# A fused attention and feed-forward layer: the order of TensorE's products and projections, and who empties keys and queries

## The chip, the cores and the metric

The kernel runs on one core of a Trainium2 chip. The metric is the time of one execution in device microseconds (us), the median of several runs.

## The reference, cut to what matters

```
x: (8, 512, 128) fp32, 16 heads of 8 columns
xn = layernorm(x)
q = heads(ct_q @ Wu_q + b) + heads(rope(ct_q @ Wq_r + b)),  ct_q = xn @ Wd_q + b
k = heads(ct_kv @ Wu_k + b) + heads(rope(xn @ Wk_r + b)),   ct_kv = xn @ Wd_kv + b
v = heads(ct_kv @ Wu_v + b)
attn = softmax(q k^T / 12) v @ Wo + b
xr, xk = mu * xn + (1 - mu) * (xn shifted by one token)
ffn = sigmoid(xr @ W_r) * (square(relu(xk @ W_k)) @ W_v)
out = x + attn + ffn
```

## The kernel before, in words

Everything is written out by hand for each engine, with semaphores between them. There are 8 batches; a batch has 4 units of 4 heads, and a unit has 8 steps, so a batch has `SPB` = 32 steps and the kernel `ALL` = 256. Below, "step 5 of a batch" is t modulo 32, "step 5 of a unit" t modulo 8. All engines run the same loop over t, each with its own `step(t)`, and stay together only by their waits.

The weights are first folded (down times up projection) on the chip, so that keys, queries and values each come from one matmul on the transposed, normalised x (`xT`). The rotation of rope touches the rows `turned`, which are multiplied by `trig`, swapped by two DMAs (`swap`), added (`sum_rotated`), and spread by two DMAs to `rot`; keys and queries add `rot`. Each of `qk` is then split on GpSimd into three bf16 parts (`split_qk`, `split_rest`), which twelve DMAs on the SP queue stack into `k_stack` and `q_stack` (`stack`), two per step. A seventh row of the stack carries minus the row maximum, so that the exponential needs no subtraction.

In step t TensorE does: scores for the exponential of head group 0 (L556), two score tiles for the row maxima of step t + 15 (`LEAD`, L545), scores for the exponential of group 1, then at odd t the product of probabilities and values for one key tile (`probs_values`, L565, 8 instructions), then, if due, a transposition of the maxima and one of nine projections. The four score matmuls use 64 rows of the array each, head groups 0 and 1 in different halves. VectorE reduces the two score tiles to row maxima (L835), ScalarE takes the two exponentials (L712) and empties the products (L719, at step 2 of a unit). At t < 0 only maxima and projections run.

PSUM has eight banks: four that ScalarE empties (`ps_exp`: exponentials, maxima, and the projections in `ACT_JOBS`), three that VectorE empties (`ps_max`: score tiles, and `turn`, `k`, `q` of `DVE_JOBS`), and one for the products. `turns()` numbers the jobs of either group in the order of the code; a job takes bank number modulo 4 or 3, and TensorE waits (`act_free`, `dve_free`) until the job 4 or 3 before it has been taken.

The table `AT` says at which step, counted from a batch's own first step, each job of that batch is due. Modulo 32 the projections stand at: vals 6, ffn_r 10, xT 12, ffn_k 16, turn 18, ffn_v 22, out 24, k 26, q 30; all even, products at all odd steps. Statistics of x are at 5 and 6 on VectorE, the gather of the finished sums at 6 (SP, L339 and L340), their reciprocal at 9 (VectorE, L819), spreading at 12 (SP), the multiplication `normalise` at 15 (GpSimd, L1021). The maxima of a unit are split on GpSimd at step 1 (`split_max`, L939 to L947) and transposed on TensorE at step 4 (`transpose_max`, L525), behind the product order of that step; SP writes them into the stack from step 4.

Before the loop stands a hand-made first batch: weights and columns arrive (`fold_in` waits for both), then `fold_q`, `fold_kv`, `fold_biases`, `transpose_x(0)` (L467), `turn(0)` (L473), keys and queries, values, ffn_r, ffn_k. VectorE converts turn, keys and queries with L798 and L812 (for batch 0: L798, L804):

```
vec.scalar_tensor_tensor(turned, bank, b_fold[:, TURN], trig, ALU.add, ALU.mult)   # L798
vec.scalar_tensor_tensor(qk[:, i, :], bank, b_fold[:, bias], rot[:, i, :], ALU.add, ALU.add)   # L812
```

Of the kernel before, what the change touches and what calls it, by code (L numbers as in the profile page):

```python
# [12 lines left out]
P = 128  # L13
# [3 lines left out]
DL = 64  # L17
# [9 lines left out]
FIRST = -28  # L27
# [19 lines left out]
IDENT, DOWN_T, UP, UP_RV, K_ROPE, Q_TURN, K_TURN, SELECT = range(8)  # L47
# [20 lines left out]
def due(job, t):  # L68

    n, off = divmod(t - AT[job], SPB)  # L70
    first = 0 if AT[job] >= -LEAD else 1
    return n if off == 0 and first <= n < B else None
# [8 lines left out]
ACT_JOBS = ("xT", "vals", "ffn_r", "ffn_k", "ffn_v", "out")  # L81
DVE_JOBS = ("turn", "k", "q")


def turns():

    act, dve = {}, {}
    for job in ("fold_q", "fold_kv", "xT", "vals", "ffn_r", "ffn_k"):
# [3 lines left out]
    for t in range(FIRST, ALL):  # L92
        if t >= 0:
            for g in range(2):
                act["exp", t, g] = len(act)
        unit = unit_before(t, -4)
        if unit is not None:
            act["max", unit] = len(act)
        for job in ACT_JOBS:
            n = due(job, t)  # L100
            if n is not None:
                act[job, n] = len(act)
        if 0 <= t + LEAD < ALL:
            for g in (1, 0):
                dve["scores", t + LEAD, g] = len(dve)
        for job in DVE_JOBS:
            n = due(job, t)
            if n is not None:
                dve[job, n] = len(dve)
# [10 lines left out]
def build(nc, x, w_fold_dram, w_late_dram, cols_dram, row_o_dram, trig_dram, ident_dram, ones_dram, zeros_dram, w_tail_dram,  # L120
# [4 lines left out]
    with ExitStack() as ctx:  # L125
# [78 lines left out]
        fold_in = sem("fold_in")  # L204
        trig_in = sem("trig_in")
# [24 lines left out]
        swap_landed = sem("swap_landed")  # L230
        rotated_ready = sem("rotated_ready")
        rot_landed = sem("rot_landed")
        rot_cleared = sem("rot_cleared")
        part1_ready = sem("part1_ready")
# [49 lines left out]
        def _(sp):  # L284
# [11 lines left out]
            def swap(n):  # L296
                sp.wait_ge(dve_taken, DVE_TURN["turn", n] + 1)
# [8 lines left out]
            def spread_rotated(n):  # L306
# [3 lines left out]
                else:  # L310
                    sp.wait_ge(dve_taken, DVE_TURN["q", n - 1] + 1)
# [90 lines left out]
            sp.dma_start(w_fold[:, :, :], w_fold_dram).then_inc(fold_in, DMA)  # L402
            sp.dma_start(cols[:, 0:OMU_R], cols_dram).then_inc(fold_in, DMA)
# [11 lines left out]
            for r in (0, 2, 5, 1, 3, 4):  # L415
                stack_part(sp, 0, r, "k")
# [7 lines left out]
        def _(pe):  # L424
# [19 lines left out]
            def fold_kv():  # L444
                bank, high = act_bank("fold_kv", 0), slice(DL, P)
                k, v = bank[:, 0:P], bank[:, P:2 * P]
                mm(k, w_fold[high, DOWN_T, :], w_fold[high, UP, :], start=True, stop=False)
                mm(k, w_fold[:, IDENT, :], w_fold[:, K_ROPE, :], start=False, stop=True)
                mm(v, w_fold[high, DOWN_T, :], w_fold[high, UP_RV, :], start=True,
# [717 lines left out]
```

## Time and profile before

| | us |
|---|---|
| runs | 437.44, 438.44, 437.46; median 437.46 |
| profiled execution | 436.28 |
| its span | 434.5 |
| busy TensorE / VectorE / ScalarE / GpSimd | 389.1 / 359.3 / 320.0 / 227.6 |
| mean granted TensorE clock | 0.95 of full |

The span runs from the first to the last instruction; the execution's time has 1.78 us around it. Busy times of TensorE are modelled from pipelined matmuls, so its share is not its peak. The clock is at 1.0 except in the fill (from about 30 to 59 us) and at the end.

### The profile page before, as it was taken

What the parts mean: (1) busy time and instruction counts of PE and PEld (TensorE: products, weight loads), DVE (VectorE), ACT (ScalarE), POOL (GpSimd) and SP (SyncE); (2) the same over time, 40 slices, a digit from 0 to 9 for tenths busy, and PEclk for the clock granted to TensorE, in tenths of its full rate; (3) what the DMA queues carried; (4) which work ended last, traced back from release to release, by engine and by line L of the source; (5) the groups of instructions that cost most, each with busy time, mean ns of one, the idle gap of its engine ahead of it and who ended that gap; (6) DMA issues with size and microseconds to landing.
All of it is one profiled execution on the core that took longest, in us unless ns stands there. A gap on an engine that the chain in (4) does not pass through costs nothing.

```text
span 434.5 us, 7584 instructions
## 1 busy us (share of the span) xinstructions
PE 389.1 (90%) x2472; PEld 119.7 (28%) x2472; DVE 359.3 (83%) x639; ACT 320.0 (74%) x630; POOL 227.6 (52%) x363
## 2 busy tenths in 40 slices
PE   5739999999899999999899999999999989988973
PEld 4312122222323223322223232322232222222213
DVE  2447899999898998999798999899899989999114
ACT  1220078888788888888788888888888888988960
POOL 4662566457645765566656765476556534400200
PEclk9965579999999999999999999999999999999995
DMA  8250132014520452125311451045211541111021
GB/s 237 48 122 14 39 81 85 30 35 124 124 71 19 115 162 69 39 78 142 101 55 59 124 143 55 15 125 152 69 41 52 143 119 35 54 51 58 30 71 44
DMA packets 38204, 35.07 MB, mean 81 GB/s; under 512 B 10420, under 2 KB 31156, under 8 KB 37940
## 3 DMA queue, kind: packets, MB, share of 16 engines
q1 hardware_dynamic: 37300, 33.79, 27.8%
q10 hardware_dynamic: 864, 0.79, 0.9%
q8 instruction: 20, 0.33, 0.3%
q14 instruction: 20, 0.16, 0.1%
HBM read 9.53 MB, written 10.48 MB: 46 GB/s over the span
## 4 chain that ended last, share of the span: by engine, by line
PE 50%; DVE 23%; issue 7%; DMA 7%; SPq 7%; ACT 3%; POOL 2%; POOLq 0%; ACTq 0%
PE ps_pv L565 18%; DVE neg_max L835 17%; PE ps_max L545 11%; PE ps_exp L556 9%; SPq L281 6%; DMA den<-pv_spill 5%; PE ps_exp L499 4%; DVE qk L812 2%; ACT probs L712 2%; PE ps_exp L514 2%; DVE turned L798 1%; PE ps_exp L467 1%; SPq L339 1%; PE ps_max L473 1%; DVE rden_c L819 1%
## 5 line engine op out<-in xcount | busy, mean ns | idle before, releaser
L835 DVE TENSOR_REDUCE neg_max<-ps_max 128x1 f32<-128x512 f32 x512 | 319.3, 682 | 25.6 <-PE ps_max L545 23.4
L712 ACT ACTIVATE probs<-ps_exp 128x512 f32<-128x512 f32 x512 | 275.1, 607 | 48.4 <-PE ps_exp L556 47.9
L545 PE MATMUL ps_max<-k_stack,q_stack 64*128 64x512 bf16 x512 | 170.0, 399 | 21.1 <-DVE neg_max L835 16.5
L556 PE MATMUL ps_exp<-q_stack,k_stack 64*128 64x512 bf16 x512 | 161.4, 386 | 0.5 <-ACT probs L712 0.2
L565 PE MATMUL ps_pv<-probs,vals 128*32 128x512 f32 x1024 | 136.7, 606 | 1.0 <-ACT probs L712 0.6
L556 PEld LDWEIGHTS ps_exp<-q_stack,k_stack 64*128 64x128 bf16 x512 | 36.1, 93 | 139.2 <-ACT probs L712 103.7
L545 PEld LDWEIGHTS ps_max<-k_stack,q_stack 64*128 64x128 bf16 x512 | 36.3, 94 | 71.6 <-DVE neg_max L835 63.7
L1021 POOL TENSOR_TENSOR attnT<-num,rden 128x512 f32<-128x512 f32 x7 | 8.9, 1266 | 40.6 <-DMA rden<-rden_spill 40.6
L565 PEld LDWEIGHTS ps_pv<-probs,vals 128*32 128x32 f32 x1024 | 20.2, 108 | 35.5 <-issue 21.2
L939 POOL TENSOR_TENSOR max_cols<-neg_max,zeros 128x16 bf16<-128x16 f32 x32 | 7.0, 219 | 41.9 <-DVE neg_max L835 41.9
L819 DVE RECIPROCAL rden_c<-den 128x64 f32<-128x64 f32 (+1 forms) x8 | 4.4, 551 | 25.1 <-DMA den<-pv_spill 25.1
L719 ACT ACTIVATE pv<-ps_pv 128x512 f32<-128x512 f32 x32 | 19.2, 600 | 5.3 <-PE ps_pv L565 5.3
L929 POOL TENSOR_SCALAR xn<-x_in,mean_var,rstd 128x128 f32<-128x128 f32 x28 | 21.8, 791 | 0.8
L923 POOL TENSOR_TENSOR rstd<-var_eps,half 128x4 f32<-128x4 f32 x8 | 8.3, 1032 | 26.4 <-DVE var_eps L792 26.4
L954 POOL TENSOR_TENSOR rotated<-turned,swapped 128x512 f32<-128x512 f32 x7 | 8.9, 1268 | 19.2 <-DMA swapped<-turned 19.2
L1003 POOL TENSOR_TENSOR gated<-gate,gated 128x512 f32<-128x512 f32 x8 | 10.2, 1275 | 15.5 <-ACT gated L699 15.5
L959 POOL TENSOR_SCALAR parts<-qk 128x512 bf16<-128x512 f32 x14 | 8.6, 617 | 17.0 <-DVE qk L812 16.5
L970 POOL TENSOR_TENSOR parts<-rest,parts 128x512 bf16<-128x512 f32 x14 | 16.2, 1157 | 1.2
L962 POOL TENSOR_TENSOR rest<-qk,parts 128x512 f32<-128x512 f32 x14 | 16.2, 1154 | 1.2
L679 ACT ACTIVATE max_rows<-ps_exp 128x128 bf16<-128x128 bf16 x32 | 9.2, 289 | 8.1 <-PE ps_exp L525 8.1
L993 POOL TENSOR_TENSOR x_bias<-x_in,row_sum 128x128 f32<-128x128 f32 x32 | 13.5, 452 | 0.0
L699 ACT ACTIVATE gated<-ps_exp 128x512 f32<-128x512 f32 x8 | 4.8, 597 | 11.4 <-PE ps_exp L499 11.4
(110 smaller groups left out, 346.5 us busy)
## 6 DMA issues: line engine op xcount, KB each, us to landing
pv_spill<-pv SPq DMA_DIRECT2D x31, 256.0 KB, 2.1
k_stack<-parts SPq DMA_DIRECT2D x48, 128.0 KB, 2.5
q_stack<-parts SPq DMA_DIRECT2D x42, 128.0 KB, 2.5
x_in<-x_dram SPq DMA_DIRECT2D x8, 256.0 KB, 2.9
out_dram<-y SPq DMA_DIRECT2D x8, 256.0 KB, 2.4
num<-pv_spill SPq DMA_DIRECT2D x7, 256.0 KB
rden<-rden_spill SPq DMA_DIRECT2D x7, 256.0 KB
q_stack<-zeros_dram SPq DMA_DIRECT2D x10, 128.0 KB, 3.5
```

The costliest lines, as they stand in the source:

```text
L281: engine.dma_start(stack_rows(to[n % 2], r), parts[:, part, i, :]).then_inc(stacked[name], DMA)
L499: last_mm = mm(tok(bank)[:, t, :], lhs[:, t * P:(t + 1) * P], w, start=True, stop=True)
L545: mm(dve_bank("scores", m, g)[:, :], q_stack[b % 2][at, pair, qt * P:(qt + 1) * P], k_stack[b % 2][at, pair, :], start=True, stop=True).th ...
L556: mm(act_bank("exp", t, g)[:, :], k_stack[b % 2][at, pair, kt * P:(kt + 1) * P], q_stack[b % 2][at, pair, :], start=True, stop=True).then_ ...
L565: last_mm = mm(ps_pv[VW * j:VW * (j + 1), :], vals[b % 2][:, kt, HPU * u + j, :], probs[:, 2 * kt + j // 2, j % 2, :], start=kt == 0, stop ...
L712: activation(probs[:, t % STEPS, g, :], act_bank("exp", t, g)[:, :], ACT.Exp, scale=SCALE).then_inc(act_taken, 1)
L719: activation(pv[unit % 2][:, :], ps_pv[:, :], ACT.Copy).then_inc(pv_taken, 1)
L835: vec.tensor_reduce(neg_max[unit % 2][:, g, c // T, c % T:c % T + 1], dve_bank("scores", m, g)[:, :], AX_X, ALU.max, negate=True).then_inc ...
L929: last_op = gp.tensor_scalar(xn[:, t, :], x_in[n % 2][:, t, :], mean_var[:, t, 0:1], rstd[:, t:t + 1], ALU.subtract, ALU.mult)
L962: gp.tensor_tensor(rest[:, name, :], qk[:, name, :], parts[:, 0, name, :], ALU.subtract).then_inc(rest_ready, 1)
L970: gp.tensor_tensor(parts[:, 2, name, :], rest[:, name, :], parts[:, 1, name, :], ALU.subtract).then_inc(part2_ready, 1)
L993: last_op = gp.tensor_tensor(x_bias[:, t, :], x_in[n % 2][:, t, :], row_sum[:, :], ALU.add)
```

## The change

Projections and products get other steps. Products of a unit are at steps 1, 3, 6, 7 instead of 1, 3, 5, 7. Modulo 32 the projections are now at: q 0, vals 2, ffn_r 10, xT 13, ffn_k 16, turn 18, ffn_v 21, out 24, k 29. At steps 5 and 6 of a unit (`MIDDLE`) product and projection are issued between the two score tiles of the step, and ScalarE takes the projection between its two exponentials; elsewhere they stay behind the scores. The maxima are transposed at step 3 of a unit, ahead of the product. Turn, keys and queries of batches 1 to 7 go to ScalarE's banks; ScalarE adds the bias, and GpSimd multiplies by `trig` and adds `rot` in operations of their own. Statistics stand at steps 0 and 2, stacking at 4 to 9, mix_r at 16 (was 4), mix_k at 20 (was 11). The first batch keeps VectorE's conversions; its weights come in two DMAs, its columns on ScalarE's queue, x is transposed between the folds; its ffn_v stands at step 5.

```diff
-FIRST = -28
+FIRST = -33
-IDENT, DOWN_T, UP, UP_RV, K_ROPE, Q_TURN, K_TURN, SELECT = range(8)
+IDENT, DOWN_T, UP, UP_RV, Q_TURN, K_TURN, K_ROPE, SELECT = range(8)
+EARLY = 6
 AT = {
-    "load_x": -68, "stats": -59, "aggregate": -58, "rstd": -58, "xn": -56, "xT": -52, "turn": -46, "swap": -45,
-    "sum": -42, "rot": -41, "k": -38, "split_k": -37, "rest_k": -35, "q": -34, "split_q": -33, "rest_q": -31,
-    "stack": -31, "zero": -25, "mix_r": -28, "vals": -26, "ffn_r": -22, "mix_k": -21, "ffn_k": -16, "square": -15,
-    "residual": -13, "ffn_v": -10, "base": -6,
-    "gated": -9, "gather": 38, "invert": 41, "spread": 44, "normalise": 47, "out": 56, "sum_y": 57, "store": 58,
+    "load_x": -72, "stats": -64, "aggregate": -62, "rstd": -60, "xn": -58, "xT": -51, "mix_r": -48, "turn": -46,
+    "trig": -45, "mix_k": -44, "swap": -43, "sum": -40, "rot": -39, "k": -35, "split_k": -34,
+    "rest_k": -32, "q": -32, "split_q": -30, "vals": -30, "rest_q": -28, "stack": -28, "ffn_r": -22, "residual": -20, "zero": -20,
+    "ffn_k": -16, "square": -14, "ffn_v": -11, "gated": -10, "base": -6,
+    "gather": 38, "invert": 41, "spread": 44, "normalise": 47, "out": 56, "sum_y": 58, "store": 59,
 }
+FIRST_AT = {"residual": -16, "square": -14, "ffn_v": 5, "gated": 6, "base": 8,
+            "gather": 38, "invert": 41, "spread": 44, "normalise": 47, "out": 56, "sum_y": 58, "store": 59}
+PRODUCT_AT = (3, 6, 7, 9)
+MIDDLE = (5, 6)
...
-            sp.dma_start(w_fold[:, :, :], w_fold_dram).then_inc(fold_in, DMA)
-            sp.dma_start(cols[:, 0:OMU_R], cols_dram).then_inc(fold_in, DMA)
+            sp.dma_start(w_fold[:, 0:EARLY, :], w_fold_dram[:, 0:EARLY, :]).then_inc(fold_in, DMA)
...
             def step(t):
                 m = t + LEAD if 0 <= t + LEAD < ALL else None
+                middle = t % STEPS in MIDDLE
                 if t >= 0:
                     scores_for_exp(t, 0)
                 if m is not None:
-                    scores_for_max(m)
+                    scores_for_max(m, 1)
+                if middle:
+                    if product(t) is not None:
+                        probs_values(*product(t))
+                    projections(t)
+                if m is not None:
+                    scores_for_max(m, 0)
                 if t >= 0:
                     scores_for_exp(t, 1)
-                if t > STEPS and t % STEPS == 1:
-                    probs_values(t // STEPS - 1, T - 1)
-                elif t > 1 and t % 2 == 1:
-                    probs_values(t // STEPS, (t % STEPS - 3) // 2)
-                unit = unit_before(t, -4)
+                unit = unit_before(t, -5)
                 if unit is not None:
                     transpose_max(unit)
+                if not middle:
+                    if product(t) is not None:
+                        probs_values(*product(t))
+                    projections(t)
...
-            pe.wait_ge(fold_in, 2 * DMA)
+            pe.wait_ge(fold_in, DMA)
             fold_q()
-            fold_kv()
+            transpose_x(0)
+            pe.wait_ge(fold_rest_in, DMA)
+            fold_k()
+            pe.wait_ge(cols_in, DMA)
             fold_biases()
-            transpose_x(0)
-            pe.wait_ge(act_taken, ACT_TURN["fold_kv", 0] + 1)
-            turn(0)
+            first_turn()
+            pe.wait_ge(act_taken, ACT_TURN["fold_k", 0] + 1)
             first_keys_queries()
+            fold_v()
+            pe.wait_ge(act_taken, ACT_TURN["fold_v", 0] + 1)
             values(0)
...
+            def take_turn(n):
+                filled("turn", n)
+                if n > 1:
+                    act.wait_ge(rotated_ready, n - 1)
+                activation(turned[:, :], act_bank("turn", n)[:, :], ACT.Identity,
+                           bias=b_fold[:, TURN:TURN + 1]).then_inc(act_taken, 1)
+
+            def take_keys_queries(name, n):
+                filled(name, n)
+                i, bias = (0, BIAS_K) if name == "k" else (1, BIAS_Q)
+                act.wait_ge(rest_ready, 2 * n - 1 + i)
+                activation(qk[:, i, :], act_bank(name, n)[:, :], ACT.Identity,
+                           bias=b_fold[:, bias:bias + 1]).then_inc(act_taken, 1)
...
+            act.dma_start(w_fold[:, EARLY:, :], w_fold_dram[:, EARLY:, :]).then_inc(fold_rest_in, DMA)
+            act.dma_start(cols[:, 0:OMU_R], cols_dram).then_inc(cols_in, DMA)
...
+            def turn_rows(n):
+                pool.wait_ge(act_taken, ACT_TURN["turn", n] + 1)
+                gp.tensor_tensor(turned[:, :], turned[:, :], trig[:, :], ALU.mult).then_inc(turned_ready, 1)
+
             def split_qk(n, name):
-                pool.wait_ge(dve_taken, DVE_TURN["kq"[name], n] + 1)
+                pool.wait_ge(act_taken, ACT_TURN["kq"[name], n] + 1)
+                pool.wait_ge(rot_landed, 2 * DMA * n)
+                gp.tensor_tensor(qk[:, name, :], qk[:, name, :], rot[:, name, :], ALU.add).then_inc(summed_ready, 1)
+                pool.wait_ge(summed_ready, 2 * (n - 1) + name + 1)
                 pool.wait_ge(stacked["kq"[name]], len(Q_PART) * DMA * n)
```

## Rows read from the trace of the kernel before

**Rows 1.** The page, part 1: busy us (share of the span) xinstructions.

```profile
PE 389.1 (90%) x2472; PEld 119.7 (28%) x2472; DVE 359.3 (83%) x639; ACT 320.0 (74%) x630; POOL 227.6 (52%) x363
```

**Rows 2.** Windows: stretch, length, busy us by engine (xcount), granted clock, DMA share, GB/s.

```profile
30.30:54.05 23.75, 22.34 (x47) 5.76 (x46) 18.71 (x31) 1.47 (x3) 10.08 (x16) 0.50 0.09 25
54.05:78.36 24.31, 23.60 (x149) 6.60 (x146) 22.61 (x45) 19.64 (x39) 14.60 (x23) 0.88 0.27 74
78.36:359.65 281.29, 266.12 (x1813) 78.36 (x1813) 259.24 (x454) 236.79 (x467) 170.16 (x269) 1.00 0.31 87
...
401.58:419.74 18.16, 16.46 (x111) 4.31 (x108) 1.71 (x3) 17.53 (x36) 3.37 (x6) 1.00 0.20 63
```

**Rows 3.** The chain that ended last: start us, us, what.

```profile
78.36 1.05 PE ps_exp L514 x2
...
359.65 1.05 PE ps_exp L514 x2
```

**Rows 4.** Timeline of VectorE: start us, us, engine line op out<-in xcount [idle before <-releaser].

```profile
242.50 8.75 DVE L835 TENSOR_REDUCE neg_max<-ps_max 128x1 f32<-128x512 f32 x14
...
251.17 0.86 DVE L781 BATCH_NORM_STATS2 stats<-x_in 128x6 f32<-128x128 f32 x4
...
253.13 0.37 DVE L789 BATCH_NORM_AGGREGATE mean_var<-stats 128x2 f32<-128x6 f32 x4
...
258.13 0.55 DVE L819 RECIPROCAL rden_c<-den 128x64 f32<-128x64 f32 x1 [0.84 <-DMA den<-pv_spill]
...
373.99 20.16 DVE L835 TENSOR_REDUCE neg_max<-ps_max 128x1 f32<-128x512 f32 x32 [0.18 <-PE ps_max L545]
```

**Rows 5.** Timeline of TensorE, a projection step and a product step.

```profile
228.70 1.16 PE L499 MATMUL ps_exp<-w_late,relu_sq 128*128 128x128 f32 x8
229.79 0.39 PE L556 MATMUL ps_exp<-q_stack,k_stack 64*128 64x512 bf16 x1
...
230.32 1.07 PE L565 MATMUL ps_pv<-probs,vals 128*32 128x512 f32 x8
231.32 0.39 PE L556 MATMUL ps_exp<-q_stack,k_stack 64*128 64x512 bf16 x1
```

**Rows 6.** Timeline of GpSimd and TensorE: reciprocals, maxima, transpositions.

```profile
219.70 1.27 POOL L1021 TENSOR_TENSOR attnT<-num,rden 128x512 f32<-128x512 f32 x1 [5.64 <-DMA rden<-rden_spill]
...
222.10 0.22 POOL L947 TENSOR_TENSOR max_cols<-max_rest,max_cols 128x16 bf16<-128x16 f32 x1
...
226.18 0.23 PE L525 MATMUL ps_exp<-ident_bf,max_cols 128*128 128x128 bf16 x1
226.34 0.39 PE L556 MATMUL ps_exp<-q_stack,k_stack 64*128 64x512 bf16 x1
...
261.21 0.61 PE L467 MATMUL ps_exp<-w_fold,xn 128*128 128x128 f32 x4
```

**Rows 7.** Timeline of TensorE around a step with neither product nor projection.

```profile
242.26 1.06 PE L565 MATMUL ps_pv<-probs,vals 128*32 128x512 f32 x8
...
244.47 0.39 PE L545 MATMUL ps_max<-k_stack,q_stack 64*128 64x512 bf16 x1 [0.24 <-DVE neg_max L835]
...
244.78 1.07 PE L565 MATMUL ps_pv<-probs,vals 128*32 128x512 f32 x8
```

**Rows 8.** Groups: line engine op names shapes xcount | busy us, mean ns | idle before.

```profile
L954 POOL TENSOR_TENSOR rotated<-turned,swapped 128x512 f32<-128x512 f32 x7 | 8.9, 1268 | 19.2 <-DMA swapped<-turned 19.2
...
L812 DVE SCALAR_TENSOR_TENSOR qk<-ps_max,b_fold,rot 128x512 f32<-128x512 f32 x14 | 10.5, 750 | 1.9 <-PE ps_max L483 1.0 <-PE ps_max L478 1.0
...
L663 ACT ACTIVATE xT<-ps_exp 128x512 f32<-128x512 f32 x8 | 4.9, 612 | 4.8 <-PE ps_exp L467 4.6 <-POOL mixed_k L982 0.2
...
L976 POOL TENSOR_SCALAR mix_a_r<-xT,cols 128x512 f32<-128x512 f32 x8 | 5.5, 693 | 3.1 <-DVE cols L882 3.1
```

**Rows 9.** Timeline of TensorE at the start.

```profile
5.01 0.79 PE L438 MATMUL ps_exp<-w_fold 64*128 64x128 f32 x2 [5.01 <-DMA cols<-cols_dram]
...
29.25 1.09 PE L467 MATMUL ps_exp<-w_fold,xn 128*128 128x128 f32 x4 [6.81 <-POOL xn L929]
```

More of the change, by code:

```diff
@@ L68, in due, with product @@
 def due(job, t):
+    if FIRST_AT.get(job) == t:
+        return 0
     n, off = divmod(t - AT[job], SPB)
-    first = 0 if AT[job] >= -LEAD else 1
-    return n if off == 0 and first <= n < B else None
+    return n if off == 0 and 1 <= n < B else None
+PRODUCT_AT = (3, 6, 7, 9)
+MIDDLE = (5, 6)
+def product(t):
+    for kt, at in enumerate(PRODUCT_AT):
+        unit = unit_before(t, at)
+        if unit is not None:
+            return unit, kt
+    return None
 def unit_before(t, off):
@@ L78, in unit_before @@
     return u if left == 0 and 0 <= u < B * UNITS else None
-ACT_JOBS = ("xT", "vals", "ffn_r", "ffn_k", "ffn_v", "out")
-DVE_JOBS = ("turn", "k", "q")
+PROJECTIONS = ("xT", "turn", "k", "q", "vals", "ffn_r", "ffn_k", "ffn_v", "out")
 def turns():
     act, dve = {}, {}
-    for job in ("fold_q", "fold_kv", "xT", "vals", "ffn_r", "ffn_k"):
+    for job in ("fold_q", "xT", "fold_k", "fold_v", "vals", "ffn_r", "ffn_k"):
         act[job, 0] = len(act)
@@ L92, in turns @@
     for t in range(FIRST, ALL):
+        jobs = [(job, due(job, t)) for job in PROJECTIONS if due(job, t) is not None]
+        middle = t % STEPS in MIDDLE
         if t >= 0:
-            for g in range(2):
-                act["exp", t, g] = len(act)
-        unit = unit_before(t, -4)
+            act["exp", t, 0] = len(act)
+        for job in jobs if middle else ():
+            act[job] = len(act)
+        if t >= 0:
+            act["exp", t, 1] = len(act)
+        unit = unit_before(t, -5)
         if unit is not None:
             act["max", unit] = len(act)
[L99 to L102, printed above, removed]
+        for job in () if middle else jobs:
+            act[job] = len(act)
         if 0 <= t + LEAD < ALL:
@@ L586, in step @@
                     transpose_x(n)
+                n = due("turn", t)
+                if n is not None:
+                    turn(n)
+                n = due("k", t)
+                if n is not None:
+                    keys(n)
+                n = due("q", t)
+                if n is not None:
+                    queries(n)
                 n = due("vals", t)
@@ L732, in step @@
                     take_xT(n)
+                n = due("turn", t)
+                if n is not None:
+                    take_turn(n)
+                for name in "kq":
+                    n = due(name, t)
+                    if n is not None:
+                        take_keys_queries(name, n)
                 n = due("vals", t)
@@ L747, in step, with take_folded @@
                     take_out(n)
[L749 to L752 removed]
+            def step(t):
+                middle = t % STEPS in MIDDLE
+                unit = unit_before(t, STEPS + 2)
+                if unit is not None:
+                    take_pv(unit)
+                if t >= 0:
+                    softmax_exp(t, 0)
+                if middle:
+                    projections(t)
+                if t >= 0:
+                    softmax_exp(t, 1)
+                unit = unit_before(t, -5)
+                if unit is not None:
+                    take_max(unit)
+                if not middle:
+                    projections(t)
+            def take_folded(job, first, blocks):
+                filled(job, 0)
+                activation(folded[:, first:first + blocks, :].rearrange("p k c -> p (k c)"),
+                           act_bank(job, 0)[:, 0:blocks * P], ACT.Copy).then_inc(act_taken, 1)
+            act.dma_start(w_fold[:, EARLY:, :], w_fold_dram[:, EARLY:, :]).then_inc(fold_rest_in, DMA)
+            act.dma_start(cols[:, 0:OMU_R], cols_dram).then_inc(cols_in, DMA)
+            take_folded("fold_q", F_Q, 2)
             act.wait_ge(edge_filled, 1)
             take_xT(0)
+            take_folded("fold_k", F_K, 1)
+            take_folded("fold_v", F_V, 1)
             for name in range(2):
```

162 lines of the change are left out of this document (71 added, 91 removed).

## The prediction, made before the change was run

> **What bounds the kernel now.** I read the busy line first [rows 1]: TensorE 90%, VectorE 83%, ScalarE 74%, GpSimd 52%. No engine is full, so the order of the work matters. Then the stretches [rows 2]: the fill before the first exponential (30.3 to 54.05 us, at half clock), a first batch, six steady batches and a last batch that runs out at 419.7. The same matmul returns at 78.36 and 359.65 us, once a batch [rows 3]: (359.65 - 78.36) / 6 = 46.88 us for 32 steps. VectorE's 64 row maxima of a batch follow each other at 20.16 / 32 = 0.63 us when nothing holds them [rows 4], 40.3 us.
>
> Now one step on TensorE [rows 5]: two pairs of score matmuls take 0.53 us (229.79 to 230.32), a projection in tokens 1.09 more (228.70 to 229.79), a product 1.00 (230.32 to 231.32). A step is "free" if it has neither. A projection of 512 columns takes 1.05 [rows 3], the transposition of x 0.6, that of the maxima 0.16 (226.18 to 226.34) [rows 6]. A batch holds 32 x 0.53 + 16 x 1.00 + 4 x 1.09 + 4 x 1.05 + 0.6 + 4 x 0.16 = 42.8 us of TensorE. Measured are 46.88, so TensorE waits 4.1 us per batch. Where: after a free step. Product to product with a free step between is 2.52 us (242.26 to 244.78) [rows 7], which is four reductions, against 2 x 0.53 + 1.00 = 2.06 of TensorE. The row that ends the wait says VectorE: the fourth score of the two steps needs the bank of the first, as there are only three, and the product stands behind it in the queue. Seven free steps (0, 2, 4, 8, 14, 20, 28) by 0.46 are 3.2 us; the reciprocal at step 9, for which VectorE first waits 0.84 us on a transfer and then works 0.55 [rows 4], brings the rest.
>
> **The change, part by part.**
>
> *VectorE loses 21 conversions* (14 as in [rows 8], 0.75 each, and 7 for turn of the same form), about 0.67 apiece in the chain, 2.0 us per batch. *ScalarE gains them.* The same tile taken by ScalarE took 0.61 [rows 8]: 1.8 us per batch, on 236.79 / 6 = 39.5 busy of 46.88 [rows 2]. 41.3 us stay under the new period, and it costs nothing as long as TensorE or VectorE needs more. The Trainium skill (ScalarE: Activation LUTs, Rules for kernel authors) speaks against this: additions belong on VectorE. The trace disagrees for this tile, fp32 out of PSUM, with 0.61 against 0.75. By that page's formula for a bias read from a column, 280 + 0.833 x 512 ns, an estimate is 0.71 a piece; the batch would come to 41.6 us of ScalarE, with the same end.
>
> *GpSimd gains* 3 operations of 1.27 [rows 8] per batch, 3.8 us on 170.16 / 6 = 28.4 [rows 2]. They lie on the way of keys and queries, which are stacked at steps 4 to 9 and needed at step 17. No cost in the middle; the tight place is steps 15 to 19, a rival below. *SP* issues the 12 stack transfers three steps later, so the gather of step 6 is no longer behind all of them. I take the 0.84 us stall as gone; bounds 0 and 0.84, and the reciprocal's own 0.55 stays.
>
> *The order.* Products are now at steps 1, 3, 6 and 7 of a unit, projections at steps 0, 2 and 5; free are 4, 5, 8, 12, 20, 26 and 28, again seven. The gain is that at steps 5 and 6 the block stands between the two scores of a step: after free step 4, the fourth score comes 1 us later by itself, and the bank is free by then. I went through the batch with three banks, a reduction of 0.63 that starts 0.4 after its score, and the TensorE durations above:
> - Steps 4 to 9: two free steps and one more. VectorE has 12 reductions, 7.56 us, TensorE 6 x 0.53 + 3 x 1.00 = 6.2. TensorE leaves step 9 at 0.4 + 7.56 - 1.9 (three banks ahead) + 0.3 + 1.0 = 7.4. Wait 1.2.
> - Step 12: the transposition of x in the middle of 13 covers it, 0. Step 20: the projection in the middle of 21, 0. Step 28: keys in the middle of 29, 0.
> - Step 26: no middle block, so the old wait, 0.5.
> - Steps 0 to 3: four blocks, TensorE 4 x 0.53 + 1.05 + 1.09 + 2 x 1.00 + 0.16 = 6.4; VectorE 8 x 0.63 = 5.0 plus the statistics of 0.86 and 0.37 [rows 4], 6.3. Even, 0.
>
> The batch: 42.8 + 1.2 + 0.5 = 44.5, and 0.3 as my allowance for small waits on ScalarE's banks: 44.8. Gain 46.88 - 44.8 = 2.1, six times 12.6 us. Bounds per batch: 42.8 with no wait at all; 46.1 if each free step still costs 0.46.
>
> *Start.* The folding starts at 5.01, held by the small column transfer [rows 9]. Moving this to another queue, sending fewer weights ahead and transposing x before the second fold can bring 0.9 us to keys and queries. But TensorE's next gate, the transposition for batch 1 at 29.25 [rows 9], hangs on a chain of the first mixing, GpSimd and VectorE. I take 0.3, bounds -0.5 (later transfers late) and 0.9. *Fill:* three conversions leave VectorE, 3 x 0.67 = 2.0. The first ffn_v goes from the fill at clock 0.50 [rows 2] into step 5 at full clock; a dense piece costs twice its 1.05 in the fill, so 1.0. The values of batch 1 go from step 6 to step 2, likely still at half clock: minus 1.0. The free steps of the first batch bring about 0.2 more. Together 2.5, bounds 0.5 and 4.5.
>
> *Last batch:* there is one projection less to place, VectorE sets the pace and ScalarE from 401.58 on (17.53 of 18.16 busy) [rows 2]. 0.3. *The tail* hangs on the partial sums of the last but one unit, in the same steps. 0.
>
> Sum: 12.6 + 2.5 + 0.3 = 15.4. The profiled execution took 436.28 us (span 434.5 and 1.78 around it); 420.9 for it. The median of the runs is 437.46, 1.2 above: **422.0 us**.
>
> **Rivals.**
>
> *A. The order brings nothing.* The middle block does not save the bank wait, as one later in the unit pays it. Then each free step costs 0.46 still: 42.8 + 3.2 = 46.0, and 0.1 of small waits, 46.1 per batch, only the stall and the reciprocal are saved, 0.8 x 6 = 4.7. With start and end 7.5: 430. For it: the number of blocks and of free steps is the same. Against it: the wait of rows 7 is on the fourth score, and the middle block moves just this. 0.24.
>
> *B. Slower: GpSimd is late with the maxima.* Their transposition moves from step 4 to step 3 of each unit and stands in TensorE's queue ahead of a product and all later scores. At steps 15 to 17 GpSimd waits for the spread reciprocals (5.64 us until 219.70), multiplies 1.27, and now has the mixing (0.69 + 0.69 + 1.27 = 2.7 us [rows 8]) between this and the splitting of the maxima, which was finished at 222.3 for a transposition at 226.18 [rows 6]. By my table the reciprocals land 1 us before step 16, the split ends 4.7 after its start, and it is wanted at 5.3. Each us later than 0.6 is a us of TensorE, seven times. Slower than before needs 2.4 us of it per batch, a landing some 3 us later than I count; at 2.8 us it is 422 + 19.6 = 442. 0.08.
>
> *C. VectorE and GpSimd hold each other up.* 21 x 1.27 = 26.7 us more of GpSimd, and the reductions would stand still for as long: up to 422 + 26.7 = 449, slower from 16 us on. Against it: fourteen reductions took 8.75 us (0.625 each) while GpSimd split the keys, as fast as the 0.63 elsewhere [rows 4]. The Trainium skill (Perfetto Trace Analysis, Optimizing Scalar/DVE Operations) warns that moving work between these two might not help, because of a shared read port; by that rule the gain of the conversions would be lost, and these rows do not bear it out. 0.02.
>
> **How the numbers follow.** 0.62 for the forecast (418 to 426: start and fill 0.5 to 4.5, 44.3 to 45.3 per batch), 0.24 for A, 0.10 for B and C, 0.04 for anything else that ends near no change. A difference below 0.3% (1.3 us) can't be told from none. Faster: 0.62 + 0.24 = 0.86. Same: 0.05. Slower: 0.09. The range takes in the best start and fill (and 44.2 a batch) below and A above: 415 to 431.
>
> **What would show it.** The L514 matmul returns every 44.8 us; the wait on VectorE at the fourth score is seen at steps 5, 9 and 27 only; no conversion stands on VectorE; reductions in an unbroken run keep 0.63; the reciprocal has no idle time on the denominators before it; step 0 comes near 51.5 us. Wrong, if the period is over 46 (A), if TensorE waits for GpSimd's last split ahead of the small transposition (B), or if reductions in an unbroken run come over 0.68 us apart (C).

## The result, and the profile after

The changed kernel takes 425.13 us (median of 4 runs, 424.97 to 427.13) against 437.45 (4 runs): ratio 0.9725, 95% interval 0.9692 to 0.9757. Faster, by 12.3 us. The prediction had 422.0 and a range of 415 to 431: the sign holds, and 3.1 us of the 15.4 did not come. The profiled execution took 425.17 us, its span 423.3, so 11.1 less than the one of before.

The page, part 1, answers to [rows 1]:

```profile
PE 382.2 (90%) x2472; PEld 119.3 (28%) x2472; DVE 346.9 (82%) x618; ACT 330.4 (78%) x652; POOL 253.2 (60%) x384
```

The 21 conversions have left VectorE (639 to 618 instructions). TensorE's share is 90% as before, so this line alone can't say whether the order has improved. The windows, by stage as in [rows 2] (busy us, count, granted clock, DMA share, GB/s; the first score for an exponential, step 0, stands at 50.95, so the first line takes in the start of it):

```profile
30.54:51.42 20.88, 18.75 (x38) 3.73 (x37) 17.35 (x29) 2.25 (x4) 13.66 (x20) 0.58 0.08 22
51.42:76.17 24.75, 24.32 (x157) 7.86 (x155) 22.82 (x44) 20.60 (x41) 20.29 (x30) 0.91 0.29 78
76.17:349.67 273.50, 262.23 (x1814) 78.28 (x1813) 248.19 (x436) 245.16 (x485) 189.97 (x285) 1.00 0.32 90
```

And the matmul of step 16 in the chain that ended last, as in [rows 3]:

```profile
76.17 1.05 PE ps_exp L547 x2
122.14 1.05 PE ps_exp L547 x2
167.30 1.05 PE ps_exp L547 x2
212.98 1.05 PE ps_exp L547 x2
...
349.67 1.05 PE ps_exp L547 x2
```

TensorE's granted clock in the fill, before and after. It was at the lower of its two levels (0.50) from 25.9 to 60.0 us before, and after from 25.2 to 55.9, with 3.4 us of full clock in between (from 35.4). In each pair the first line is the fill from the first score maxima on, the second the rest of the first batch up to step 16:

```profile
30.27:60.00 29.73, 28.32 (x66) 6.89 (x69) 24.66 (x41) 5.91 (x11) 14.60 (x25) 0.50 0.16 42
60.10:78.36 18.26, 17.55 (x131) 5.50 (x123) 16.56 (x35) 15.20 (x31) 10.02 (x15) 1.00 0.23 63
```

```profile
30.54:55.80 25.26, 23.10 (x50) 4.64 (x49) 20.95 (x38) 4.85 (x9) 17.57 (x28) 0.57 0.07 18
56.00:76.17 20.17, 19.77 (x145) 6.86 (x143) 19.01 (x35) 17.80 (x37) 16.19 (x23) 1.00 0.35 96
```

The gain by stage: the first step 16 comes 78.36 - 76.17 = 2.2 us sooner; six batches take 273.50 instead of 281.29, 7.8 less (1.3 each); the rest, 425.17 - 349.67 = 75.5 against 76.6, 1.1 less. The sum is 11.1. The period is 273.50 / 6 = 45.58, and the batches differ: 45.97, 45.16, 45.68. Something in them has no fixed length.

To find it I took the start of every product on TensorE (L597, at steps 1, 3, 6 and 7 of a unit) and the distance to the next, batch by batch. In batches 1 to 5 fourteen of the sixteen distances repeat within 0.02 us. Two do not:

| | from the product at step 9 to that at 11 | from 17 to 19 | a batch without the excess |
|---|---|---|---|
| before, batch 0, then 1 to 6 | 3.16; 5.00, 3.74, 4.87, 3.74, 3.91, 4.05 | 3.13 | 46.04 |
| after, batch 0, then 1 to 6 | 3.32; 5.31, 3.89, 4.39, 3.83, 3.98, 4.14 | 3.29, but 4.15 in batch 5 | 44.61 |

Batch 0 has no sums of a batch before it to invert, so its step 9 shows the distance without the reciprocal: 3.32. (It has no output projection at step 24 either, so it is 0.63 shorter there.) In the other six the excess is 5.6 us, 0.94 per batch; before it was 6.3, 1.06 per batch. So the order and the conversions gave 46.04 - 44.61 = 1.43 a batch, and the wait that I had taken as gone is still there. The timelines of VectorE and of SP's queue in one batch show it:

```profile
243.57 5.60 DVE L907 TENSOR_REDUCE neg_max<-ps_max 128x1 f32<-128x512 f32 x9
249.94 0.55 DVE L891 RECIPROCAL rden_c<-den 128x64 f32<-128x64 f32 x1 [0.77 <-DMA den<-pv_spill]
250.41 2.42 DVE L907 TENSOR_REDUCE neg_max<-ps_max 128x1 f32<-128x512 f32 x4
```

```profile
242.16 0.54 SPq L303 DMA_DIRECT2D k_stack<-parts  x1
...
244.69 0.60 SPq L303 DMA_DIRECT2D k_stack<-parts  x1
245.33 0.61 SPq L303 DMA_DIRECT2D q_stack<-parts  x1
246.05 0.56 SPq L361 DMA_DIRECT2D num<-pv_spill  x1
246.65 0.60 SPq L362 DMA_DIRECT2D den<-pv_spill  x1
247.29 0.60 SPq L303 DMA_DIRECT2D k_stack<-parts  x1
```

The gather of the denominators is issued at 246.65 and has landed by 249.94. SP takes about 0.64 us per issue, and the six stack transfers of steps 4 to 6 are ahead of the gather (`num`, then `den`), from 242.16 on. VectorE stands still for 0.77 with its reductions behind the reciprocal.

The new pieces, by groups, beside [rows 8]:

```profile
L732 ACT ACTIVATE qk<-ps_exp,b_fold 128x512 f32<-128x512 f32 x14 | 9.6, 687 | 5.8 <-PE ps_exp L505 3.3 <-PE ps_exp L510 2.5
L1028 POOL TENSOR_TENSOR qk<-qk,rot 128x512 f32<-128x512 f32 x14 | 17.8, 1272 | 24.2 <-ACT qk L732 24.2
L907 DVE TENSOR_REDUCE neg_max<-ps_max 128x1 f32<-128x512 f32 x512 | 317.1, 682 | 31.3 <-PE ps_max L577 31.0
```

### The profile page after: what moved, and what is told of

The parts are those of the page before. It is cut to its first block, busy times and chain, and to the rows that moved or that the text cites. A ratio compares the mean times of both kernels' runs of the same rounds, so it can differ in the third digit from the quotient of the medians.

```text
span 423.3 us, 7616 instructions
## 1 busy us (share of the span) xinstructions
PE 382.2 (90%) x2472; PEld 119.3 (28%) x2472; DVE 346.9 (82%) x618; ACT 330.4 (78%) x652; POOL 253.2 (60%) x384
## 4 chain that ended last, share of the span: by engine, by line
PE 46%; DVE 19%; POOL 15%; issue 8%; DMA 7%; SPq 3%; ACT 2%; POOLq 0%; ACTq 0%; DVEq 0%
DVE neg_max L907 15%; PE ps_pv L597 15%; PE ps_max L577 11%; PE ps_exp L588 8%; DMA den<-pv_spill 4%; PE ps_exp L532 4%; SPq L303 2%; POOL qk L1028 2%; PE ps_exp L547 2%; PE ps_exp L500 2%; ACT probs L771 2%; POOL parts L1042 2%; POOL rest L1034 2%; PE ps_exp L505 1%; PE ps_exp L494 1%
## 5 line engine op out<-in xcount | busy, mean ns | idle before, releaser
L771 ACT ACTIVATE probs<-ps_exp 128x512 f32<-128x512 f32 x512 | 271.1, 604 | 31.4 <-PE ps_exp L588 28.6
L577 PE MATMUL ps_max<-k_stack,q_stack 64*128 64x512 bf16 x512 | 162.7, 395 | 16.4 <-DVE neg_max L907 16.1
L588 PE MATMUL ps_exp<-q_stack,k_stack 64*128 64x512 bf16 x512 | 150.3, 384 | 0.6 <-ACT probs L771 0.3
L597 PE MATMUL ps_pv<-probs,vals 128*32 128x512 f32 x1024 | 136.4, 605 | 0.7 <-ACT probs L771 0.5
L588 PEld LDWEIGHTS ps_exp<-q_stack,k_stack 64*128 64x128 bf16 x512 | 33.9, 94 | 108.8 <-ACT probs L771 64.8
L577 PEld LDWEIGHTS ps_max<-k_stack,q_stack 64*128 64x128 bf16 x512 | 34.7, 94 | 93.9 <-DVE neg_max L907 89.3
L1028 POOL TENSOR_TENSOR qk<-qk,rot 128x512 f32<-128x512 f32 x14 | 17.8, 1272 | 24.2 <-ACT qk L732 24.2
L597 PEld LDWEIGHTS ps_pv<-probs,vals 128*32 128x32 f32 x1024 | 20.2, 107 | 34.9 <-issue 19.8
L732 ACT ACTIVATE qk<-ps_exp,b_fold 128x512 f32<-128x512 f32 x14 | 9.6, 687 | 5.8 <-PE ps_exp L505 3.3
L1079 POOL TENSOR_TENSOR y<-y,base 128x512 f32<-128x512 f32 x7 | 8.9, 1269 | 7.9 <-ACT y L765 7.9
```

The source lines that it names most:

```text
L577: mm(dve_bank("scores", m, g)[:, :], q_stack[b % 2][at, pair, qt * P:(qt + 1) * P], k_stack[b % 2][at, pair, :], start=True, stop=True).th ...
L588: mm(act_bank("exp", t, g)[:, :], k_stack[b % 2][at, pair, kt * P:(kt + 1) * P], q_stack[b % 2][at, pair, :], start=True, stop=True).then_ ...
L597: last_mm = mm(ps_pv[VW * j:VW * (j + 1), :], vals[b % 2][:, kt, HPU * u + j, :], probs[:, 2 * kt + j // 2, j % 2, :], start=kt == 0, stop ...
L771: activation(probs[:, t % STEPS, g, :], act_bank("exp", t, g)[:, :], ACT.Exp, scale=SCALE).then_inc(act_taken, 1)
L1028: gp.tensor_tensor(qk[:, name, :], qk[:, name, :], rot[:, name, :], ALU.add).then_inc(summed_ready, 1)
```

## The experiments

All times are medians in us. Before was measured again beside each set: 436.98, 436.78 and 436.91; the intervals below are of the ratio to it.

| kernel | median | ratio, 95% interval |
|---|---|---|
| no middle blocks | 433.97 | 0.9925 [0.9899, 0.995] |
| products at odd steps | 438.29 | 1.0029 [1.0003, 1.0055] |
| before + conversions moved | 438.39 | 1.0029 [1.0002, 1.0057] |
| after, conversions on VectorE | 431.72 | 0.987 [0.984, 0.9899] |
| gather earlier | 422.21 | 0.9659 [0.9618, 0.97] |
| reciprocal later | 422.00 | 0.9653 [0.9614, 0.9693] |
| both of these | 422.72 | 0.9673 [0.9652, 0.9695] |
| multiplication later alone | 425.07 | 0.9734 [0.9707, 0.976] |
| gather earlier, multiplication later | 418.74 | 0.9585 [0.957, 0.9599] |
| weights on one queue | 424.40 | 0.9711 [0.9671, 0.9752] |
| gather, multiplication, one queue | 417.80 | 0.9568 [0.9552, 0.9584] |

**What the order brings.** First the middle blocks taken away: product and projection always behind the scores, everything else as in the changed kernel.

```diff
-MIDDLE = (5, 6)
+MIDDLE = ()
```

> The changed kernel with no middle steps: products and projections of steps 5 and 6 stand behind the scores again, the steps stay the same. Theory T: the free steps 4, 12, 20 and 28 then pay the bank wait of about 0.5 us each again: 1.5 to 2 us per batch, 436 us (434 to 438). Rival A of the prediction (the wait is paid elsewhere anyway): 425 to 426.

433.97, within the expected range: 8.8 us are lost. The distances say where, in every batch: 3.72 instead of 3.12 after the product of step 3 and after that of step 11, 4.15 instead of 3.38 after 19, 4.12 instead of 3.34 after 27; the next distance of each gets 0.22 to 0.27 back. Net 1.8 per batch for four free steps, so 0.45 each; the prediction had 0.46 for one. Six batches lose 10.6 by this, and get 2.2 back at step 9, where the excess is 3.4 in all instead of 5.6. TensorE around step 12 of one batch (the second line waits for its bank, and the third and the transposition stand behind it):

```profile
212.68 0.38 PE L577 MATMUL ps_max<-k_stack,q_stack 64*128 64x512 bf16 x1
213.44 0.39 PE L577 MATMUL ps_max<-k_stack,q_stack 64*128 64x512 bf16 x1 [0.39 <-DVE neg_max L907]
213.45 0.39 PE L588 MATMUL ps_exp<-q_stack,k_stack 64*128 64x512 bf16 x1
213.76 0.66 PE L494 MATMUL ps_exp<-w_fold,xn 128*128 128x128 f32 x4
```

With the middle block the transposition (L494) stands between the two scores, and this wait is not in the trace. Rival A is out. The prediction had named the places where TensorE would still wait for VectorE, steps 5, 9 and 27. In a batch without the two varying waits (batch 3 of the kernel with gather earlier and multiplication later, below) these are all there are:

```profile
194.67 0.39 PE L577 MATMUL ps_max<-k_stack,q_stack 64*128 64x512 bf16 x1 [0.22 <-DVE neg_max L907]
199.59 0.39 PE L577 MATMUL ps_max<-k_stack,q_stack 64*128 64x512 bf16 x1 [0.25 <-DVE neg_max L907]
225.04 0.39 PE L577 MATMUL ps_max<-k_stack,q_stack 64*128 64x512 bf16 x1 [0.38 <-DVE neg_max L907]
```

Then the product of step 6 back at step 5 of a unit, where the projections of steps 13, 21 and 29 are:

```diff
-PRODUCT_AT = (3, 6, 7, 9)
+PRODUCT_AT = (3, 5, 7, 9)
```

> The changed kernel with the second product of a unit at step 5 again instead of 6, still between the two score tiles. Theory T: at steps 13, 21 and 29 two pieces of 1.0 and 1.05 us then stand between two score tiles, longer than the three banks last (1.9 us), and step 6 becomes free, followed by a product behind its scores: 0.3 to 0.6 us per unit, 431 us (428 to 434). Rival: only the middle place matters, not the step: 425 to 426.

438.29, outside the range that I expected (428 to 434), and no better than the kernel before. Where no projection shares step 5 (3 to 7) nothing changes: 1.75 + 3.16 against 3.12 + 1.80. Where one does, the pairs of distances are 1.75 + 3.67 against 3.12 + 1.80 (11 to 15), 1.75 + 4.18 against 3.38 + 1.75 (19 to 23), 1.75 + 4.14 against 3.34 + 1.75 (27 to 31): 2.1 us per batch. Product and projection in one middle are 2.1 us in which VectorE is offered no new score. The next step is free and TensorE then stands at the bank wait, so the time is not made up. So the middle place helps only with one block in it.

**What the conversions bring.** They are first moved alone in the kernel before, then undone alone in the kernel after.

```diff
 # in the kernel before
-ACT_JOBS = ("xT", "vals", "ffn_r", "ffn_k", "ffn_v", "out")
-DVE_JOBS = ("turn", "k", "q")
+ACT_JOBS = ("xT", "vals", "ffn_r", "ffn_k", "ffn_v", "out", "turn", "k", "q")
+DVE_JOBS = ()
...
+            def take_turn(n):
...
+            def take_keys_queries(name, n):
...
```

> The kernel before (437.5 us) with the conversions alone moved: turn, keys and queries of batches 1 to 7 emptied by ScalarE, multiplied and added on GpSimd; steps, order and start as before. Theory T: the intervals with turn, keys or queries were 3.13 us, as long as TensorE's own work (2 x 0.53 + 1.00 + 1.05 = 3.11), so VectorE's 0.67 was hidden there and a steady batch stays at 46.9; only the fill gains, 2.0 us: 435.5 us (434 to 437). Rival D: VectorE's time is the bound and each conversion counts, 2.0 us per batch: 421 to 424.

```diff
 # in the kernel after
-PROJECTIONS = ("xT", "turn", "k", "q", "vals", "ffn_r", "ffn_k", "ffn_v", "out")
+PROJECTIONS = ("xT", "vals", "ffn_r", "ffn_k", "ffn_v", "out")
+DVE_JOBS = ("turn", "k", "q")
...
```

> The changed kernel with the conversions back on VectorE as in the kernel before, in the new steps and order. Theory T: with the order's waits gone VectorE has less slack, and it now pays: at step 0 (statistics and queries, 7.0 us of VectorE against 6.4 of TensorE in steps 0 to 3) 0.5 us, at steps 28 to 31 0.3, and 2.0 in the fill: 433 us (430 to 435). Rival O: the order is all of the gain and the conversions none: 425 to 427. Rival D (the conversions are the gain): 437 or more.

Moved alone they bring nothing (438.39 against 436.78), and the 2.0 us that I expected in the fill did not reach the time. In the profiled execution, from the first score maxima to the first step 16 it is 46.9 us instead of 48.1, so 1.2 are there; but the first maxima come 0.9 later, the waits at step 9 are 0.9 longer in all, and the tail behind the last product 1.2. Why these three differ was not followed. The steady distances are those of the kernel before, with a conversion or without: TensorE's wait at a free step comes from how the scores are spaced, and a conversion fits into VectorE's idle time. Undone in the changed kernel they cost 6.6 us (431.72 against 425.13, measured in another set): a batch without its excess is 45.7, that is 1.1 more, in three places (3.80 for 3.34 at 27, 1.89 for 1.75 at 30, 3.86 for 3.32 at step 1 of the next batch, around k and q), but nothing around turn at 18. The fill, from the first score maxima to the first product, is 61.24 - 31.05 = 30.2 instead of 57.92 - 30.54 = 27.4; up to the first step 16 it is 2.1 more. Part of this is TensorE's clock: with the conversions on VectorE the granted clock stayed at 0.50 until 61.1 us here and 60.0 in the kernel before, and in the eleven other kernels until 55.1 to 57.5. How much of the fill is the conversions' own time and how much the clock was not separated. So everything else in the change (the order above all, with the new steps and the start) is worth 5.1 us without the conversions, the conversions alone nothing, both 12.3. The terms do not add.

**The wait for the denominators.** Two ways to take it away: issue the gather at step 4 ahead of the stack transfers, or invert at step 10.

```diff
-    "gather": 38, "invert": 41, ...
+    "gather": 36, "invert": 41, ...
...
+                n = due("gather", t)
+                if n is not None:
+                    gather(n)
                 for i, r in enumerate(STACK_ORDER):
...
-                n = due("gather", t)
-                if n is not None:
-                    gather(n)
```

Here and below the lines of `AT` are cut behind what changes, and `FIRST_AT`, for batch 0, gets the same new numbers.

> The changed kernel (425.1 us) with one edit: the gather of the sums and denominators is issued by SP two steps earlier (step 4) and ahead of that step's stack transfers. Theory T: TensorE's product-to-product time from step 9 to step 11, 3.83 to 5.31 us in the changed kernel, is 3.32 plus VectorE's wait on the denominators, which land late only because SP issues six stack transfers ahead of them; the excess adds up to 5.6 us over six batches. Expected: the interval falls to 3.3 to 3.6 in every batch, no idle time ahead of the reciprocal, 420 us (419 to 422). Rival R1: the transfer itself is slow beside the stack traffic and the wait only moves; then 424 to 425.

```diff
-    "gather": 38, "invert": 41, ...
+    "gather": 38, "invert": 42, ...
```

> The changed kernel with the reciprocal due at step 10 instead of 9 (VectorE and SP), the gather where it is. Theory T: one step more (1.5 us) covers the waits of 0.77 to 1.34 us, not the one of 2.25; and steps 10 and 11 have slack on VectorE, so that its 0.55 is free too. 421 us (420 to 422.5). R1 (the wait only moves): 424 to 425. If the reciprocals then reach GpSimd too late for the multiplication at step 15, TensorE waits for the maxima at step 19 and the gain is less.

The third has both edits.

> The gather at step 4 ahead of the stack transfers and the reciprocal at step 10, both edits together. Theory T: the wait is gone with the first; the second only moves 0.55 us of VectorE from the stretch of steps 4 to 9, where VectorE sets the pace, to one where TensorE does: 0.2 to 0.5 per batch more, 418 us (417 to 420). Rival: nothing beyond the gather alone.

422.2, 422.0 and 422.7: each wins about 3 of the 5.6 us, only about half of what I expected, and both together no more. With the gather early the stall is gone; the reciprocal follows its reductions without idle time, and the distance from 9 to 11 is 3.32 or 3.33 in all batches:

```profile
107.83 4.31 DVE L907 TENSOR_REDUCE neg_max<-ps_max 128x1 f32<-128x512 f32 x7
112.06 0.54 DVE L891 RECIPROCAL rden_c<-den 128x64 f32<-128x64 f32 x1
```

But the distance from 17 to 19 grew from 3.29 to 4.56, 4.01, 4.15, 3.29, 4.30: another wait of 3.9 us in all, where the changed kernel had 0.9, so 3.0 come back. With the reciprocal at step 10 it is 2.4 in all, with both edits 4.4, and in both the excess at step 9 is gone. GpSimd and TensorE in the same kernel, steps 15 to 19:

```profile
121.40 1.27 POOL L1093 TENSOR_TENSOR attnT<-num,rden 128x512 f32<-128x512 f32 x1 [7.60 <-DMA rden<-rden_spill]
122.66 0.68 POOL L1048 TENSOR_SCALAR mix_a_r<-xT,cols 128x512 f32<-128x512 f32 x1
123.32 0.68 POOL L1049 TENSOR_SCALAR mix_b_r<-xT,cols 128x512 f32<-128x512 f32 x1
124.09 1.27 POOL L1054 TENSOR_TENSOR mixed_r<-mix_a_r,mix_b_r 128x512 f32<-128x512 f32 x1
125.32 0.22 POOL L1004 TENSOR_TENSOR max_cols<-neg_max,zeros 128x16 bf16<-128x16 f32 x1
...
126.21 0.22 POOL L1012 TENSOR_TENSOR max_cols<-max_rest,max_cols 128x16 bf16<-128x16 f32 x1
```

```profile
126.49 0.23 PE L558 MATMUL ps_exp<-ident_bf,max_cols 128*128 128x128 bf16 x1 [1.20 <-POOL max_cols L1012]
126.65 1.07 PE L597 MATMUL ps_pv<-probs,vals 128*32 128x512 f32 x8
```

This is rival B of the prediction, link by link: GpSimd waits for the spread reciprocals, multiplies, mixes, and only then splits the maxima; TensorE's transposition waits for the split, with the product and all scores behind it. In the changed kernel it is already there, once (4.15 in batch 5). The groups count it for the weight load of the transposition, in the changed kernel and with the gather early:

```profile
L558 PEld LDWEIGHTS ps_exp<-ident_bf,max_cols 128*128 128x128 bf16 x32 | 3.1, 96 | 11.8 <-issue 9.6 <-POOL max_cols L1012 2.2
```

```profile
L558 PEld LDWEIGHTS ps_exp<-ident_bf,max_cols 128*128 128x128 bf16 x32 | 3.1, 96 | 16.0 <-issue 9.1 <-POOL max_cols L1012 6.9
```

TensorE reaches step 19 sooner by what the first wait no longer takes, but the reciprocals don't land sooner. Their way back is in SP's queue too, behind the second half of the stack transfers: ready at 112.60, they are sent at 115.11.

```profile
112.53 0.60 SPq L303 DMA_DIRECT2D k_stack<-parts  x1
...
115.11 0.60 SPq L368 DMA_DIRECT2D rden_spill<-rden_c  x1
...
117.94 0.59 SPq L374 DMA_DIRECT2D rden<-rden_spill  x1
```

Counted from the product of step 3, the multiplication of this batch starts at 121.40 - 103.29 = 18.1, in the changed kernel at 121.22 - 102.87 = 18.35; in batch 3 at 17.7 against 17.3. If this is the chain, it is enough to take the multiplication out from in front of the split. Its result is not wanted before step 24.

```diff
-    "gather": 36, "invert": 41, "spread": 44, "normalise": 47, ...
+    "gather": 36, "invert": 41, "spread": 44, "normalise": 49, ...
```

> Gathering at step 4 and, besides, the multiplication attnT two steps later in GpSimd's program (behind the split of a unit's maxima, not ahead of mix_r and that split). Theory (GpSimd waits for the inverted denominators with the split queued behind it, and TensorE's transposition of the maxima waits for the split): the product at step 17 is followed by the next after 3.3 us in every batch, where it was 4.0 to 4.6 with the gathering early, the idle time of TensorE's maxima weights on GpSimd (6.9 us) is gone, and the profiled span falls from 421.0 by about 3.9 to 417; median about 418.3. Rival (TensorE would have lost that time elsewhere, to VectorE's reductions that give the banks): 421 to 422.

```diff
-    "gather": 38, "invert": 41, "spread": 44, "normalise": 47, ...
+    "gather": 38, "invert": 41, "spread": 44, "normalise": 49, ...
```

> The changed kernel with the multiplication two steps later and nothing else. Theory (the denominators' wait at step 9 is a cost of its own, 5.6 us over six batches, and stays; of the split's wait the changed kernel has one stall of 0.9 us): 424 to 424.5. Rival (GpSimd's lateness is what the changed kernel loses, and the wait for the denominators would be made up later): 421 or less.

418.74 and 425.07. With the gather early and the multiplication late, steps 9 and 17 have no excess in any batch, five batches in a row last 44.60 or 44.61, and the period is (343.56 - 76.56) / 6 = 44.50. GpSimd mixes while the reciprocals travel, splits as soon as VectorE has the maxima, and multiplies behind the split, for which it has no wait left (the weight load of the transposition waits 0.9 us for GpSimd in the whole kernel, instead of 6.9):

```profile
117.61 0.69 POOL L1048 TENSOR_SCALAR mix_a_r<-xT,cols 128x512 f32<-128x512 f32 x1 [3.84 <-ACT xT L709]
...
121.75 0.22 POOL L1004 TENSOR_TENSOR max_cols<-neg_max,zeros 128x16 bf16<-128x16 f32 x1 [1.42 <-DVE neg_max L907]
...
122.83 1.27 POOL L1093 TENSOR_TENSOR attnT<-num,rden 128x512 f32<-128x512 f32 x1
```

The multiplication later alone brings nothing (425.07 against 425.13 for the changed kernel, measured in another set): its distances from 9 to 11 are 6.03, 3.82, 3.80, 3.88, 4.57, 3.59, and from 17 to 19 always 3.29. The wait for the denominators comes first and hides the other.

**The start.** The changed kernel sends the second part of the weights and the columns from ScalarE's queue, at the same time as x from SP's. Here they stand behind the first part on SP's queue:

```diff
+            sp.dma_start(w_fold[:, EARLY:, :], w_fold_dram[:, EARLY:, :]).then_inc(fold_rest_in, DMA)
+            sp.dma_start(cols[:, 0:OMU_R], cols_dram).then_inc(cols_in, DMA)
...
-            act.dma_start(w_fold[:, EARLY:, :], w_fold_dram[:, EARLY:, :]).then_inc(fold_rest_in, DMA)
-            act.dma_start(cols[:, 0:OMU_R], cols_dram).then_inc(cols_in, DMA)
```

> The changed kernel with the second part of the weights and the columns issued by SP behind the first part, none by ScalarE. In the changed kernel x landed at 4.33 us instead of 3.25 and the start of the maxima at 30.54 instead of 30.27. Theory T: the two transfers on ScalarE's queue take their turn beside x and make it late; on one queue x lands at 3.3 again and all that hangs on the normalised x comes up to 1 us earlier: maxima from 29.5 to 30.0, 424.4 us. Rival: the start hangs on the weights and not on x: no change or later.

The statistics and the first fold in the changed kernel, and then on one queue:

```profile
4.33 0.87 DVE L863 BATCH_NORM_STATS2 stats<-x_in 128x6 f32<-128x128 f32 x4 [3.45 <-DMA x_in<-x_dram]
5.38 0.79 PE L462 MATMUL ps_exp<-w_fold 64*128 64x128 f32 x2 [5.38 <-DMA w_fold<-w_fold_dram]
```

```profile
3.65 0.87 DVE L863 BATCH_NORM_STATS2 stats<-x_in 128x6 f32<-128x128 f32 x4 [2.77 <-DMA x_in<-x_dram]
4.63 0.79 PE L464 MATMUL ps_exp<-w_fold 64*128 64x128 f32 x2 [4.63 <-DMA w_fold<-w_fold_dram]
```

Both are 0.7 us sooner, the first score maxima 0.5 (30.05 against 30.54). The time, 424.40 with runs from 422.28 to 425.90, can't show half a microsecond, as the wait at step 9 varies by more; that it fell on the expected 424.4 is luck. (In its profiled execution, 425.90, the granted clock fell to 0.50 once more, from 207.0 to 210.4, behind a wait at step 9 in which TensorE had worked 1.60 of 3.50 us, and the distance from 11 to 14 was 4.46 instead of 3.12.) So it was tried again on the kernel without that wait:

> The same with the second weight DMA and the columns on SyncE's queue behind the first instead of ScalarE's. Theory: the input lands 0.7 us sooner and the first score maxima start 0.5 us sooner, so about 0.5 us under the kernel with only the multiplication late: about 417.8. Rival: the first 0.5 us is lost again in the fill, no difference.

417.80 (417.71 to 418.14) against 418.74 (418.11 to 418.93): 0.9 us, more than the 0.5 expected; the four runs of each just touch. In this pair of profiled executions x is there at 3.62 instead of 4.50, and the first maxima start 1.1 us sooner (29.77 against 30.91), which the spans show as 1.2. This is the fastest version: 19.1 us under the kernel before, 7.3 under the changed one.

## Why the prediction was right, and where it was wrong

**The order: right, in its size too.** My working gave 44.5 us for a batch, and 44.8 with an allowance of 0.3. A batch free of the two varying waits takes 44.61, and with both taken away the period is 44.50. Steps 4 to 9 lasted 7.44 us (forecast 7.4), steps 0 to 3 6.45 (6.4), and TensorE's waits stand at steps 5, 9 and 27, as forecast. The wait of a free step that the middle block saves is 0.45 (0.46). Rival A, which I gave 0.24, has no support left. What the prediction did not say is that order and conversions need each other: its table had no conversions on VectorE, and so priced only the pair. It also said that the reciprocal's own 0.55 stays, and left it out of the sum of steps 4 to 9; the runs show it at no cost, as with the gather early the distance from 9 to 11 is 3.32 with a reciprocal (batches 1 to 6) and without (batch 0).

**The step that failed: "I take the 0.84 us stall as gone".** It is the term that makes the difference: 0.94 us a batch, 5.6 in all, where 0 was set down. I had argued that the gather is no longer behind all twelve stack transfers. True, but six are still ahead of it (steps 4 to 6, at 0.64 us each on SP's queue), and with steps now shorter the reciprocal at step 9 is wanted sooner. I had 0.84 in the text as the upper bound and chose the other end for no row; the measured mean lies even above that bound. Rows of SP's queue in the trace of before would have priced it: so many issues ahead, then the way from issue to landing, set against VectorE's arrival at step 9.

**Rival B: the mechanism is real, the price was not.** The chain stands in the trace as I had written it, with little slack, as counted: one stall of 0.86 in the changed kernel, 3.9 us, in four of five batches, once the earlier wait is gone. At 0.08 for a time of 442 I had asked only whether it makes the kernel slower; as a tax of 0.1 to 1 us per batch on the forecast it was likelier than that and belonged in the sum.

**Start: wrong sign, small.** Forecast 0.3 sooner; the transposition for batch 1 came at 29.52 instead of 29.25 [rows 9]. I had priced what leaves the queue ahead of the weights, and not what the transfers on the second queue do to x, whose statistics start at 4.33 instead of 3.25. **Fill:** forecast 2.2 together; from the first maxima to the first step 16 it is 45.63 against 48.09, 2.5. The total fits better than its parts: the clock was at full level 4 us sooner, at 55.9 instead of 60.0, which was in no term (I had taken 0.50 for the fill as it was), and moved alone the conversions showed 1.2 of their 2.0. So part of the agreement is luck. **End:** 1.1 instead of 0.3. Most of it lies behind the last product, where I had set 0: from there to the end of the span it is 13.78 us instead of 14.74. VectorE's last multiplication for the other units waited 1.10 for the spread reciprocals before, and 0.15 after:

```profile
426.02 0.69 DVE L912 TENSOR_TENSOR attnT<-num,rden 96x512 f32<-96x512 f32 x1 [1.10 <-DMA rden<-rden_spill]
```

```profile
414.81 0.69 DVE L977 TENSOR_TENSOR attnT<-num,rden 96x512 f32<-96x512 f32 x1 [0.15 <-DMA rden<-rden_spill]
```

**ScalarE's pieces** took 0.69, not the 0.61 that I took from a tile without a bias column. The Trainium skill's formula for a bias read from a column (ScalarE: Activation LUTs, What ACT_TABLE_LOAD costs) gave an estimate of 0.71, and this trace is nearer to it. ScalarE had room for it: it was busy 245.16 of 273.50. The Trainium skill (ScalarE: Activation LUTs, Rules for kernel authors) would leave such additions on VectorE; here that costs 6.6 us, though a piece takes 0.75 there [rows 8] and 0.69 on ScalarE. What counts is in whose order the piece stands.

**Rival C** is out. A single reduction takes 682 ns in the mean of the whole kernel, as before, and as they overlap, nine of them took 5.60 us in a run (0.62 each), though GpSimd works 190.0 of 273.5 us instead of 170.2 of 281.3. The shared SBUF read port of which the Trainium skill warns (Perfetto Trace Analysis, Optimizing Scalar/DVE Operations) is not seen at work in this 0.62: these reductions read PSUM.

Sum of the profile: forecast 15.4, measured 11.1. The difference is 6 x 0.78 = 4.7 for the period (44.61 + 0.94 + 0.14 for the two waits, less 0.10 as the first of the six is batch 0 there, without the output projection of step 24 and so 0.63 shorter, is 45.59 against 44.8), 0.3 at the start and in the fill, and 0.8 the other way at the end.

## What to carry to other kernels

Work out a tight order with its banks as a table of starts; here such a table was right to 0.1 us in 44.6 (44.5 without the allowance). Then ask of every fixed-step job that waits on a transfer when the transfer is issued and how many issues its queue has ahead of it, since a shorter period pulls the consumer forward and not the transfer. When one wait is taken away, look for the next engine whose in-order queue has the same data in front of something urgent; the two have to go together. Lengths that vary from batch to batch, where the other distances repeat within 0.02 us, pointed to transfers here.

## What the runs showed of the hardware that was not expected

The issue of one stack transfer on SP's queue lasts 0.60 us nearly always, but now and then longer: five of 91 took 0.75 to 1.44 in the changed kernel, four of 90 took 0.74 to 1.84 in the kernel before. In batch 1 of the changed kernel the issue just ahead of the gather took 1.44, and that batch has the longest excess at step 9, 2.0 us; that the one makes the other was not tried. The input lands later when a second queue sends at the same time: in nine kernels with the weights on two queues the statistics of x start at 4.11 to 4.87 us, in the four with one queue at 3.25 to 3.65. The granted clock of the fill rose to its full level between 55.1 and 57.5 us in all eleven kernels whose conversions are on ScalarE, and at 60.0 and 61.1 in the two with them on VectorE; why was not tried.
